# Moving masks, weight low parts, a weight load and two spreads in a fused decoder layer

### What does this kernel compute?

```python
# x (64, 64, 256), ctx (64, 64, 128)
x = layernorm(x + self_attn(x, Wq, bq, Wk, bk, Wv, bv, Wo, bo))      # 16 heads of 16, causal, ALiBi
x = layernorm(x + cross_attn(x, ctx, pos, pos, Wq, Wkv, Wout, bout)) # 32 heads of 8, rope on q and k
x = layernorm(x + (silu(x @ Wg.T) * (x @ Wu.T)) @ Wd.T)              # hidden 1024
```

### Which lines change?

Mask and identity casts go from VectorE to GpSimd. GpSimd adds the output bias and makes the cross key weight's low part earlier, and makes the low parts of wq, wo and wg only once VectorE's spread of tile 1 is done; the low parts of the down weights wait for VectorE's spread of the first cross tile. The up weights are loaded right behind the gate weights, and the splits on ScalarE change places with `probs` and `plain`. On VectorE the cross spread goes ahead of the residual, the statistics and the norm, and the second `wu` low part goes between the maxima. TensorE makes the second maxima product of the cross-attention ahead of the transposed input.

```diff
--- before.py
+++ after.py
@@ -453,8 +453,8 @@
         shift_row(S, 0)
         load_late(1)
         load_ffn("wg")
+        load_ffn("wu")
         shift_row(S, 1)
-        load_ffn("wu")
         move_rows(C, 0, 1)
         load_ffn_down(0)
         load_rows(C, 0, 1)
@@ -482,6 +482,15 @@
                 nc.gpsimd.memset(values(L, t, b)[:, :, :, L.d:L.d + 1], 1.0).then_inc(s_vset, 1)
                 pool.wait_ge(s_vset, n + 2 + b)
 
+        def masks():
+
+            pool.wait_ge(s_pack, 16)
+            for mask, raw in ((mask_q, "mask_q"), (mask_k, "mask_k")):
+                nc.gpsimd.tensor_copy(mask[:].rearrange("p (h n) -> p h n", n=SEQ),
+                                      part[raw].rearrange("p (h n) -> p h n", h=1).to_broadcast([P, 512 // SEQ, SEQ]))\
+                    .then_inc(s_mask, 1)
+            nc.gpsimd.tensor_copy(ident_bf[:], ident).then_inc(s_mask, 1)
+
         def ctx_input(t):
             pool.wait_ge(s_ctx, 16)
             nc.gpsimd.tensor_copy(cx[t][0][:], ctx_raw[t]).then_inc(s_chi, 1)
@@ -526,18 +535,20 @@
         nc.gpsimd.memset(ones[:], 1.0).then_inc(s_ones, 1)
         zero_values(S, 0)
         zero_values(S, 1)
+        masks()
         ctx_input(0)
         ctx_input(1)
+        out_bias(S, 0)
+        out_bias(S, 1)
         cw.split_low(pool, nc.gpsimd, "wv")
+        cw.split_low(pool, nc.gpsimd, "wk")
         sw.split_low(pool, nc.gpsimd, "wo")
         for done in (*S.qkproj, S.vproj):
             pool.wait_ge(done, NT)
         waits_alone(pool)
         pool.dma_start(K3[C][C.SPLIT:C.ROWS_X].bitcast(F16), a["x_k_rows"].to_broadcast([1, NT, NG * TOK]))\
             .then_inc(C.const_rows, 16)
-        out_bias(S, 0)
-        out_bias(S, 1)
-        cw.split_low(pool, nc.gpsimd, "wk")
+        pool.wait_ge(S.spread[1], NT * len(S.spreads(1)))
         cw.split_low(pool, nc.gpsimd, "wq")
         cw.split_low(pool, nc.gpsimd, "wo")
         fw.split_low(pool, nc.gpsimd, "wg", 0)
@@ -550,10 +561,11 @@
         out_bias(C, 0)
         zero_values(C, 1)
         by_cos(2)
+        inverse_deviation(S, 1, 0)
+        inverse_deviation(S, 1, 1)
+        pool.wait_ge(C.spread[1], len(C.spreads(1)))
         fw.split_low(pool, nc.gpsimd, "wd0")
-        inverse_deviation(S, 1, 0)
         fw.split_low(pool, nc.gpsimd, "wd1")
-        inverse_deviation(S, 1, 1)
         out_bias(C, 1)
         by_cos(3)
         inverse_deviation(C, 0, 0)
@@ -707,15 +719,15 @@
         cw.split_high(act, "wo")
         probs(S, 0, 0)
         probs(S, 0, 1)
-        fw.split_high(act, "wg", 0)
         probs(S, 0, 2)
         probs(S, 0, 3)
+        fw.split_high(act, "wg", 0)
         attn_high(S, 0, 0)
         fw.split_high(act, "wg", 1)
         plain(0)
         attn_high(S, 0, 1)
+        plain(1)
         fw.split_high(act, "wu", 0)
-        plain(1)
         fw.split_high(act, "wu", 1)
         probs(S, 1, 0)
         probs(S, 1, 1)
@@ -732,9 +744,9 @@
         attn_high(S, 1, 1)
         rot_high(2)
         rows_high(0)
-        fw.split_high(act, "wd1")
         spread_q(C, 0)
         input_high(S, 1)
+        fw.split_high(act, "wd1")
         plain(3)
         rot_high(3)
         rows_high(1)
@@ -827,6 +839,8 @@
 
         def spread_q(L, t):
             wait_q_rows(dve, L, t)
+            if L is S and t == 0:
+                dve.wait_ge(s_pack, 16)
             if L is C:
                 dve.wait_ge(S.xscore, S.STEPS * (t + 1))
                 fw.wait(dve, ("wg", "wu")[t])
@@ -929,15 +943,6 @@
             dve.wait_ge(f_act, n + 1)
             nc.vector.scalar_tensor_tensor(hid[n % 2], hid[n % 2], 0.5, ffn_banks(t, j)[1][:],
                                            ALU.mult, ALU.mult).then_inc(f_hid, 1)
-
-        def masks():
-
-            dve.wait_ge(s_pack, 16)
-            for mask, raw in ((mask_q, "mask_q"), (mask_k, "mask_k")):
-                nc.vector.tensor_copy(mask[:].rearrange("p (h n) -> p h n", n=SEQ),
-                                      part[raw].rearrange("p (h n) -> p h n", h=1).to_broadcast([P, 512 // SEQ, SEQ]))\
-                    .then_inc(s_mask, 1)
-            nc.vector.tensor_copy(ident_bf[:], ident).then_inc(s_mask, 1)
 
         def last_hidden_low():
             dve.wait_ge(f_hhi, NT * JOBS)
@@ -964,7 +969,6 @@
             nc.vector.tensor_scalar(cos, cos, -1.0, HALF_PI, ALU.mult, ALU.add).then_inc(step, 1)
 
         angles()
-        masks()
         low(0, 0, 0)
         low(0, 0, 1)
         third_copy(dve, nc.vector, S, 0, 0)
@@ -1019,17 +1023,18 @@
         rot_low(2)
         rows_low(0)
         third_copy(dve, nc.vector, C, 0, 0)
-        normed(S, 1, 0)
+        spread_q(C, 0)
         add_residual(S, 1, 1)
         statistics(S, 1, 1)
-        spread_q(C, 0)
+        maxima(C, 0, 0)
+        normed(S, 1, 0)
         normed(S, 1, 1)
-        maxima(C, 0, 0)
         maxima(C, 0, 1)
         input_low(S, 1)
         fw.split_low(dve, nc.vector, "wu", 0)
         maxima(C, 0, 2)
         maxima(C, 0, 3)
+        fw.split_low(dve, nc.vector, "wu", 1)
         maxima(C, 0, 4)
         maxima(C, 0, 5)
         maxima(C, 0, 6)
@@ -1038,7 +1043,6 @@
         shifts(C, 0)
         by_sin(3)
         rotated(3)
-        fw.split_low(dve, nc.vector, "wu", 1)
         rot_low(3)
         rows_low(1)
         third_copy(dve, nc.vector, C, 1, 0)
@@ -1376,8 +1380,8 @@
         transpose_attn(S, 1, 1)
         project_out(S, 1, 1)
         max_scores(C, 0, 0)
+        max_scores(C, 0, 1)
         transpose_input(S, 1)
-        max_scores(C, 0, 1)
         max_scores(C, 0, 2)
         max_scores(C, 0, 3)
         project(1, 0)
```

### What did one profiled run look like?

The page is one execution under the profiler, slowest core; times in us unless marked ns, Lnnn a source line. Parts: engine busy times, 40 slices in busy tenths (PEclk is TensorE's granted clock), DMA queues, the critical chain, the costliest instruction groups (busy, mean ns, idle before and its releaser), DMA issues.

```text
span 172.9 us, 3648 instructions; the slowest of 8 cores (167.7 to 172.9 us)
## 1 busy us (share of the span) xinstructions
PE 125.6 (73%) x1212; PEld 103.8 (60%) x1212; DVE 107.6 (62%) x206; ACT 69.6 (40%) x112; POOL 51.7 (30%) x59
## 2 busy tenths in 40 slices
PE   1999979527984497330593279859999999999950
PEld 1678645314773366230492178547789999999940
DVE  0449989996267228888678864955344565357642
ACT  2268992620520565776110791314353421243100
POOL 6004040990237206567302000001101422234411
PEclk9999997555589789855555556995799999999998
DMA  4993402700007006461000000000000000000101
GB/s 126 193 319 109 121 6 71 299 0 0 4 0 246 0 5 165 135 199 47 0 4 0 4 4 0 6 6 4 0 4 0 0 4 0 0 0 6 61 0 63
DMA packets 4449, 9.54 MB, mean 55 GB/s; under 512 B 1138, under 2 KB 2290, under 8 KB 4163
## 3 DMA queue, kind: packets, MB, share of 16 engines
q1 hardware_dynamic: 4208, 9.13, 17.0%
q10 hardware_dynamic: 191, 0.18, 0.7%
q0 software_dynamic: 32, 0.01, 0.0%
HBM read 8.18 MB, written 1.08 MB: 54 GB/s over the span
## 4 chain that ended last, share of the span: by engine, by line
PE 52%; DVE 23%; issue 12%; ACT 5%; DMA 4%; DVEq 1%; POOLq 0%; SPq 0%; ACTq 0%
DVE q L834 7%; PE pv L1244 5%; DVE maxima L842 5%; PE max_scores L1111 4%; PE chain L1111 4%; PE max_scores L1112 4%; PE max_scores L1113 4%; PE chain L1113 3%; PE chain L1112 3%; PE chain L1128 3%; PE max_scores L1195 3%; DMA q<-in_f_wu 3%; PE scores L1225 3%; PE chain L1118 2%; DMA qkv_bias<-in_qkv_bias 1%
## 5 line engine op out<-in xcount | busy, mean ns | idle before, releaser
L515 POOL TENSOR_TENSOR rstd<-rstd,minus_half 128x1 f32<-128x1 f32 x12 | 8.0, 663 | 49.5 <-DVE rstd L897 49.5
L636 ACT ACTIVATE probs<-scores 128x512 f32<-128x512 f32 x24 | 13.8, 594 | 22.1 <-PE scores L1225 21.6
L1244 PE MATMUL pv<-values,probs 128*64 128x64 f32 x384 | 19.2, 270 | 3.8 <-ACT probs L636 3.8
L1244 PEld LDWEIGHTS pv<-values,probs 128*64 128x64 f32 x384 | 17.8, 182 | 5.6 <-issue 5.1
L842 DVE TENSOR_REDUCE maxima<-max_scores 128x8 f32<-128x512 f32 x23 | 15.2, 687 | 8.7 <-PE max_scores L1195 8.4
L834 DVE TENSOR_SCALAR q<-q_rows,small_inputs 96x2048 f16<-96x2048 f16 x10 | 15.4, 1592 | 0.5 <-DVE q_rows L351 0.2
L1195 PE MATMUL max_scores<-x_k,q 96*128 96x64 f16 x128 | 7.9, 223 | 9.3 <-DVE q L834 7.5
L521 POOL TENSOR_TENSOR attn_w_then_hidden<-s_k,attn_w_then_hidden 128x512 fp32r<-128x512 f32 x7 | 9.0, 1290 | 15.4 <-ACT attn_w_then_hidden L677 15.4
L1195 PEld LDWEIGHTS max_scores<-x_k,q 96*128 96x128 f16 x128 | 6.4, 117 | 11.0 <-issue 10.5
L1225 PE MATMUL scores<-q,x_k 97*64 97x256 f16 x64 | 8.0, 358 | 3.2 <-DMA q<-maxima_t 2.8
L677 ACT ACTIVATE attn_w_then_hidden<-s_k 128x512 fp32r<-128x512 f32 x8 | 5.0, 631 | 13.0 <-DVE s_k L930 13.0
(11 more groups left out here) (185 smaller groups left out, 378.9 us busy)
## 6 DMA issues: line engine op xcount, KB each, us to landing
probs<-in_late_w SPq DMA_DIRECT2D x2, 512.0 KB, 7.3
q<-in_f_wg SPq DMA_DIRECT2D x1, 1024.0 KB, 7.7
q<-in_f_wu SPq DMA_DIRECT2D x1, 1024.0 KB, 5.2
probs<-in_f_wd SPq DMA_DIRECT2D x2, 512.0 KB, 5.6
x_k<-in_x_T SPq DMA_DIRECT2D x2, 256.0 KB, 5.7
stream<-in_x_tok SPq DMA_DIRECT2D x1, 512.0 KB, 10.2
cos_sin<-cos_sin_table SPq DMA_DIRECT2D x1, 512.0 KB, 4.9
k_split_parts<-k SPq DMA_DIRECT2D x4, 128.0 KB
```

Of the source, the lines that this page charges most:

```text
L515: nc.gpsimd.tensor_tensor(rstd[:, t, pr:pr + 1], rstd[:, t, pr:pr + 1], minus_half[:], ALU.pow).then_inc(L.rstd, 1)
L636: nc.scalar.activation(PT[pr][:, bass.ts(x, 512)], psX[k % 2][:], ACT.Exp).then_inc(L.exp, 1)
L1244: last = nc.tensor.matmul(psO[pr][(h % 2) * SEQ:(h % 2 + 1) * SEQ, col:col + VW], PT[pr][:, bass.ts(h, SEQ)], vb(L, t)[:, pr, h * L.VS:h * ...
```

### What were the times without the change?

| what | before |
|---|---|
| median of 3 runs | 175.02 us (175.01 to 178.49) |
| profiled execution, its own time | 174.41 us |
| its span, slowest core (of 167.7 to 172.9) | 172.9 us |
| TensorE, VectorE, ScalarE, GpSimd busy | 125.6, 107.6, 69.6, 51.7 us |
| chain that ended last, by engine | PE 52%, DVE 23%, issue 12%, ACT 5%, DMA 4% |
| granted TensorE clock, 0 to 30 us | 0.97 |
| 30 to 50 us | 0.54 |
| 50 to 60 us | 0.93 |
| 60 to 84 us | 0.71 |
| 84 to 112 us | 0.60 |
| 112 to 173 us | 0.93 |

### What happened to the run time?

New time over old: 0.936, so faster.

The changed kernel takes 163.93 us (median) against 176.75 us in the same comparison; the ratio is 0.936, 95% interval 0.932 to 0.940. Medians here and in the experiments can hold disturbed executions, which the ratios leave out; where the two part, as in the last experiment, the ratio counts.

The account below looks back on a forecast made before the run. VectorE and TensorE were taken to wait for each other in turn, with two waits standing out. 175.0 - 4.7 - 4.6 - 1.0 = 164.7 us, put at 165.2 us for partial absorption by VectorE, range 161.5 to 170.

Parts of the forecast that it names:

- The held spread: Second self-attention tile: VectorE's query spread freed of GpSimd's work, TensorE's wait before the maxima products goes; 4.7 us, not 7.5.
- The load of the up weights: ScalarE, ahead of the rope input copy: with the load early, 4.9 us go, less about 0.3 us; counted 4.6 us.
- The give-back of 0.3 us for the queued splits: ScalarE, once the load wait goes: the queued splits give back about 0.3 us of the 4.9 us.
- The clock: Granted clock 0.54 from 30 to 50 us: a shorter gap ahead of that TensorE work may return 1 us.
- The cross part: First cross spread starts about 2.1 us earlier, second norm ends about 0.4 us later, gating later maxima; counted 0.
- slow case: Bias adds reach first spread (≤2.5 us), down low parts double up ones (1.2 us each), feed-forward loses a tenth: 174 us.
- The masks: Masks leaving VectorE give nothing: TensorE's value projection ends at 21.77 us, after the first spread.

Follow-up runs that it names:

- the last experiment: Changed kernel with GpSimd's low parts of the down weights waiting for the four self-attention norms, not the cross spread: ratio 0.923 (0.914 to 0.932), median 163.23 us.

### Why was the prediction right in its main terms and wrong in one?

The main cause of the outcome is two waits, both on the path that sets the end, and both gone: VectorE's spread of the second query tile, held by GpSimd (8.92 us before, 1.41 us after, in the slowest core), and ScalarE's wait of 5.5 us for a late load. The two stretches of the kernel that hold them fell by 5.1 and 5.4 us, out of 11.8 us in all. The forecast was 165.2 us (161.5 to 170); the kernel came out at 0.936 of the time before, 163.8 us on a base of 175.0.

**The held spread, forecast at 4.7 us: right.** Before, VectorE's spread of the second query tile took 8.3 to 9.3 us in seven of eight cores while GpSimd ran two bias adds and four subtractions in a row, and 1.41 us in the one core where those began after it. The forecast counted only the 4.7 us for which TensorE stood still, as it was busy with value products for the rest. In that one core the stretch from the spread to the first residual took 12.8 us against some 17.2 in its neighbours, so 4.4 us; over the change its median fell from 17.2 to 12.1 us. GpSimd's part of the change alone took the kernel from 174.3 to 167.4 us, with the spread at 1.41 us in all eight cores. The Trainium skill (SBUF — State Buffer, "Who interferes with whom") says that a `tensor_scalar` in a 2-port mode and a GpSimd operation want the same port pair, and that the other "fully blocks"; the trace agrees (1.41 us free, 8.92 us behind GpSimd). By the same section `tensor_reduce` never contends on this chip, and the trace agrees as far as it goes: two maxima from 79.35 us, which read PSUM, took 1.28 us together while GpSimd subtracted from 78.59 to 81.65 us, as two do in the kernel before with GpSimd idle (88.00 us, 1.28 us).

**The load of the up weights, forecast at 4.6 us: right, a little small.** It was issued behind the second row of maxima, and ScalarE waited 5.5 us for it with the copy of the rope input behind that wait. The stretch from the first residual to the second rope shuffle fell from 15.7 to 10.3 us, so 5.4; with the one line that issues the load moved, and nothing else, it fell as far, and the kernel went from 173.9 to 166.9 us. The give-back of 0.3 us for the queued splits did not show.

**The clock, forecast at 1.0 us behind the held spread: about that size, but elsewhere.** TensorE's granted clock from 30 to 50 us rose from 0.54 to 0.75 in the slowest core. The stretch from the second spread to the first residual fell 0.4 us more than the 4.7 of the wait, but that is less than this stretch differs between runs in which the spread was free (11.6 to 13.2 us), so no clock gain is shown there. What is shown is the stretch between the first residuals of the two cross tiles: its median fell by 1.1 us, and the clock alone does that. In 64 cases, eight kernels on eight cores, it took 10.8 to 10.9 us at a granted clock of 1.00, 11.9 to 12.0 us at 0.86 and 12.2 to 13.1 us at 0.73 to 0.76; six cores of the kernel before were below 1.00 there and two of the changed one. Why the clock is down there in more cores of the kernel before was not isolated.

**The cross part, forecast at 0: right in the sum, wrong in its steps.** The forecast had the first cross spread start 2.1 us earlier, the second norm end 0.4 us later, and the query projection with it. Counted from the first residual of the second tile, and as medians of the cores, the spread started 2.2 us earlier (8.2 to 5.9 us) and the second norm ended 0.4 us later (12.7 to 13.0 us), but that this 0.4 came out is luck: it was worked out on the slowest core, where it became 1.5 us. The step that failed is that the norms would be free. The forecast did not see that GpSimd's 2.34 us subtraction for the down weights, now started when the cross spread is done, would fall on the two norms that had been put right behind that spread. They took 2.88 us in place of 0.8, in all eight cores. Nor did it see that the kernel before had such a hold too: there the cross spread of three operations took 3.0 to 4.2 us in seven of eight cores, and 2.1 us in all eight after. The second up low part took 2.19 us in place of 1.22 next to the other subtraction; the forecast had that only in its slow case. With the low parts held until the norms were done the two norms took 0.73 us and the kernel 0.923 of the time before, against 0.936 for the changed one, which is 2.3 us on 175.0. So the subtraction on the norms cost about 2 us, which is about what the earlier spread had won. With the cross part undone the kernel took 0.930 of the time before (0.922 to 0.939), not told apart from the changed kernel.

**The masks, forecast at 0: nothing contradicts it.** The spread of the first tile started at 19.04 us in place of 19.35 in the slowest core, and the first maxima product of TensorE came no earlier. In the slow case of the forecast the bias adds reach into this first spread, and that came true in small: in two of eight cores it took 2.3 us in place of 1.41. The masks were not priced by a run of their own. The largest term of that slow case, a tenth of the long feed-forward stretch, did not come at all: from the first residual of the second cross tile to the end every kernel took 41.8 us. (The terms of that case, 2.5, twice 1.2 and 5.1 us, make 174.7 us on the 164.7, not 174.)

**What the parts are worth together.** GpSimd's part alone gave 3.9%, the load with ScalarE's reorderings 4.7%, and both together 7.0% and not 8.6%. Part of the overlap is that one of ScalarE's reorderings also shortens the held spread, from 8.3 to 9.3 us down to 6.0 to 6.9, by taking the gate weight's subtraction out of GpSimd's run: with the reorderings beside the early load the stretch behind that spread was 15.3 us, without them 17.2. What is left of the overlap lies within the intervals of the three ratios. The wait for the spreads that the change adds on GpSimd is not a cause: without it the kernel took 0.939 of the time before (0.931 to 0.947).

### What carries over to other kernels?

When a VectorE operation between SBUF tensors takes several times what the same shape takes elsewhere, look at what GpSimd does in that time and in what order the two started; price it by how long the consumer stands still (4.7 us here), not by the longer duration (7.5 us). Moving a GpSimd operation away from one VectorE operation puts it on another: look up what VectorE does at the new place, and prefer a place where it reduces, reads PSUM or waits. A load whose buffer is free early should not stand in a queue behind a wait for computed data.

### What did the runs show of the hardware?

- A hold can be as long as a run of GpSimd operations, not as one of them. In the slowest core before, GpSimd worked without a pause from 30.67 to 39.13 us, and VectorE's two operations, 0.7 us each when free, took 3.04 and 5.96 us. VectorE got in once: the first operation ended at 33.80 us, 0.6 us after the two bias adds, and the 128x256 subtraction that had begun at 33.12 us took 1.26 us in place of 0.73. The second did not get in among the three subtractions behind it and ended at 39.69 us, 0.6 us after the last. In core 0 the second operation alone took 8.67 us across six GpSimd operations (31.06 to 38.97 us).
- Starting first can save one operation, but not the ones behind it. With the wait for the spreads taken out on GpSimd, a spread began 0.12 us ahead of GpSimd: its first operation took 0.75 us, its second 1.76 us, and GpSimd's two operations 1.76 and 1.70 us in place of 1.25. It is no rule: in core 1 of the kernel before, an operation that began 0.25 us ahead of the bias adds, while GpSimd issued a transfer, took 3.38 us.
- A collision can depend on small differences between cores. The spread was free in one of eight cores before and in three of eight with only the load moved. GpSimd's run stands behind TensorE's value projection, and that ended later where the clock fell earlier: in core 2 before, the granted clock was 0.50 from 26 to 34 us and the projection ended at 31.28 us; in core 3 it was 0.82 and 28.06 us. In both kernels the cores with a free spread are those with 0.50 or 0.51 in that window, and all others have 0.52 to 0.89.
- The same 10.9 us of work, with TensorE in the path, took 1.1 us more where the granted clock averaged 0.86 and up to 2.3 us more at 0.73 to 0.76, in every kernel and core of the case.
